# x stored by column tiles in 4 KB lines, first tile on two DMA queues, 40 dummy matmuls and an early gelu table load: a bidirectional RG-LRU layer on eight cores

**Profiler page.** How to read it: one execution, slowest core, us unless ns; L and a number is a source line. 1 busy time by engine, 2 the same in 40 slices (tenths; PEclk the granted TensorE clock), 3 DMA queues, 4 the chain that set the end, 5 groups by cost and what they waited for, 6 DMA issues and landing times.

```text
span 628.6 us, 7036 instructions; the slowest of 8 cores (620.9 to 628.6 us)
## 1 busy us (share of the span) xinstructions
PE 564.7 (90%) x2560; PEld 251.4 (40%) x2560; DVE 326.7 (52%) x284; ACT 281.7 (45%) x236; POOL 142.2 (23%) x189
## 2 busy tenths in 40 slices
PE   1779999999999999999999999819999999997950
PEld 0324444444444444444444444304444444443420
DVE  0314410002677777766777763254665665666861
ACT  3052012334777676777767634112333343342332
POOL 1106020000400010000000002213445444555542
PEclk9979999999999999999999999959999999999975
DMA  8999982002492223222321039870546654434421
GB/s 172 155 294 176 167 128 48 1 1 34 58 153 42 33 35 48 35 34 37 49 33 18 3 86 263 317 202 18 133 62 132 160 149 118 101 85 134 133 84 68
DMA packets 42450, 62.89 MB, mean 100 GB/s; under 512 B 19632, under 2 KB 19632, under 8 KB 42288
## 3 DMA queue, kind: packets, MB, share of 16 engines
q1 hardware_dynamic: 31904, 43.52, 26.0%
q0 software_dynamic: 10368, 18.88, 20.7%
q10 hardware_dynamic: 144, 0.04, 0.1%
HBM read 68.72 MB, written 8.39 MB: 123 GB/s over the span
## 4 chain that ended last, share of the span: by engine, by line
PE 77%; DMA 9%; DVE 5%; POOL 3%; issue 2%; ACT 2%; SPq 1%; DVEq 0%; POOLq 0%; ACTq 0%
PE psB L206 22%; PE psA L206 22%; PE psA L247 13%; PE psB L305 6%; PE psB L288 5%; DMA A<-x 4%; PE psA L197 3%; PE psB L197 3%; DMA A<-xn 2%; PE psB L247 2%; DVE A L416 2%; DMA A<-Wffn 1%; POOL A L786 1%; DMA A<-Wxf 1%; DVE A L436 1%
## 5 line engine op out<-in xcount | busy, mean ns | idle before, releaser
L206 PE MATMUL psB<-A 128*128 128x512 bf16 x640 | 141.4, 379 | 0.0
L206 PE MATMUL psA<-A 128*128 128x512 bf16 x640 | 141.4, 379 | 0.0
L247 PE MATMUL psA<-A 128*128 128x512 bf16 x448 | 100.8, 379 | 0.0
L206 PEld LDWEIGHTS psB<-A 128*128 128x128 bf16 x640 | 62.7, 98 | 75.5
L206 PEld LDWEIGHTS psA<-A 128*128 128x128 bf16 x640 | 62.6, 98 | 75.6
L305 PE MATMUL psB<-A 128*128 128x512 bf16 x240 | 58.7, 401 | 20.7 <-DVE A L391 15.3
L551 ACT ACTIVATE A<-A,dvec_sb 128x512 bf16<-128x512 f32 x32 | 22.9, 721 | 98.0 <-DVE A L401 97.9
L247 PEld LDWEIGHTS psA<-A 128*128 128x128 bf16 x448 | 43.8, 98 | 52.9
L373 DVE TENSOR_TENSOR A<-A 128x2048 f32<-128x2048 f32 x16 | 36.7, 2293 | 52.1 <-ACT A L541 52.1
L368 DVE TENSOR_SCALAR A<-A,dvec_sb 128x2048 f32<-128x2048 f32 x16 | 20.6, 1286 | 73.0 <-ACT A L536 72.7
L288 PE MATMUL psB<-A 128*128 128x512 bf16 x240 | 54.2, 379 | 0.9 <-DVE A L408 0.8
(11 more groups left out here) (63 smaller groups left out, 506.0 us busy)
## 6 DMA issues: line engine op xcount, KB each, us to landing
A<-x SPq DMA_DIRECT2D x16, 512.0 KB, 10.5
A<-x SPq DMA_DIRECT2D x32, 256.0 KB, 4.3
A<-xn SPq DMA_DIRECT2D x16, 512.0 KB, 5.2
out<-A SPq DMA_DIRECT2D x16, 512.0 KB, 5.2
A<-Wffn SPq DMA_DIRECT2D x8, 512.0 KB, 11.9
A<-Wxf POOLq DMA_DIRECT2D x8, 256.0 KB, 8.7
A<-Wxb POOLq DMA_DIRECT2D x8, 256.0 KB, 12.0
A<-Wgxf POOLq DMA_DIRECT2D x8, 256.0 KB, 4.0
```

The source lines that it names most:

```text
L206: last = e.matmul(ps[:, t * 512:(t + 1) * 512], wt[:, k * 128:(k + 1) * 128], mv[:, k * 2048 + t * 512: k * 2048 + (t + 1) * 512], start=k ...
L247: mm = e.matmul(ps, a4[:, c:c + 128], hv[:, k * 2048 + t * 512: k * 2048 + (t + 1) * 512], start=d == 0 and k == 0, stop=d == 1 and k == C ...
```

**Starting point.**

| | before |
|---|---|
| time, median of 3 runs | 629.65 us (629.33 to 629.68) |
| time of the profiled execution | 630.59 us |
| its span, slowest core (core 1) | 628.6 us |
| spans of the eight cores | 620.9 to 628.6 us |
| mean granted TensorE clock, by core | 0.961 to 0.967 |
| TensorE busy with matmuls | 564.7 us, 90% of the span |
| VectorE, ScalarE, GpSimd busy | 326.7, 281.7, 142.2 us |
| share of TensorE in the chain that ended last | 77% |
| share of loads of x in it | 4% |

**Reference program.**

```python
def _rglru(x, a_logit, Wx, Wgx, Wga, Wo, reverse):
    x = x @ Wx
    gate_x, gate_a = sigmoid(x @ Wgx), sigmoid(x @ Wga)
    a = gate_a * sigmoid(a_logit)
    xin = sqrt(1.0 - a * a) * (gate_x * x)
    h = linear_scan(a, xin, reverse)        # h[s] = a[s] * h[s-1] + xin[s]
    return h @ Wo

xg = gelu(x)
y  = (_rglru(xg, *fwd, reverse=False) + _rglru(xg, *bwd, reverse=True)) / 2 + x
x1 = layernorm(x + gelu(y) @ ld_W + ld_b + x)
f  = clip((x1 @ sign(W_ffn).T) * scale + bias, -100, 100)
out = layernorm(x1 + f)
```

**Patch.** The host lays x out as 128 partitions by 16384, tile by tile, so that one piece of a tile is one line of 4 KB in each partition where it was two lines of 2 KB. (The later loads of x for the residual stay at 2 KB lines, from the new layout.) Pieces 1 and 3 of the first tile are issued by ScalarE, 0 and 2 by SyncE. The second x tile waits for block 5 of Wxf instead of block 3, and the third has no wait of its own any more. VectorE clears 512 columns of A3, TensorE runs 40 matmuls on them into PSUM bank 7, and ScalarE takes a gelu of 8 of those columns, both before any of the real work.

```diff
-    x_hbm = nc.dram_tensor("x", [D, S], F32, kind="ExternalInput")
+    x_hbm = nc.dram_tensor("x", [128, CH * S], F32, kind="ExternalInput")
     def x_piece(t, kk):
-        return x_hbm.ap()[kk * 256:(kk + 1) * 256, t * 512:(t + 1) * 512].rearrange(
-            "(c p) s -> p c s", c=2)
+        return x_hbm.ap()[:, t * 4096 + kk * 1024: t * 4096 + (kk + 1) * 1024]
     def pe_program(e):
+        e.wait_ge(s_warm, 1)
+        for i in range(40):
+            e.matmul(bank(7), a3[:, 0:128], a3[:, 0:512], start=True, stop=True)
     def dve_program(e):
+        e.memset(a3[:, 0:512], 0.0).then_inc(s_warm, 1)
         e.memset(mhalf_sb.ap(), -0.5).then_inc(s_const, 1)
     def act_program(e):
+        e.dma_start(xs_ap(0, 1), x_piece(0, 1)).then_inc(d_x[1], 16)
+        e.dma_start(xs_ap(0, 3), x_piece(0, 3)).then_inc(d_x[3], 16)
         e.dma_start(vecs_sb.ap(), vecs_hbm.ap()).then_inc(d_vec, 16)
+        e.wait_ge(s_warm, 1)
+        e.activation(x1v(0)[:, 0:8], a3[:, 0:8], AF.Gelu_apprx_tanh).then_inc(s_pre, 1)
+        e.wait_ge(s_pre, 1)
     def sp_program(e):
-        for t in range(NT):
+        e.dma_start(xs_ap(0, 0), x_piece(0, 0)).then_inc(d_x[0], 16)
+        e.dma_start(xs_ap(0, 2), x_piece(0, 2)).then_inc(d_x[2], 16)
+        for t in range(1, NT):
             if t == 1:
-                e.wait_ge(d_wx[3], 16)
-            if t == 2:
-                e.wait_ge(d_wx[7], 16)
+                e.wait_ge(d_wx[5], 16)
             if t == 3:
-                e.wait_ge(d_x[7], 16)
                 e.wait_ge(s_xg, 4)
             for kk in range(4):
-                e.dma_start(pair(xs_ap(t, kk)), x_piece(t, kk)).then_inc(d_x[4 * t + kk], 16)
+                e.dma_start(xs_ap(t, kk), x_piece(t, kk)).then_inc(d_x[4 * t + kk], 16)
         def xd(u):
-            e.dma_start(xd_ap(u), x_hbm.ap()[o * 128:(o + 1) * 128, t * 512:(t + 1) * 512]
+            e.dma_start(xd_ap(u), x_hbm.ap()[:, t * 4096 + o * 512: t * 4096 + (o + 1) * 512]
                         ).then_inc(d_xd[u if u < 8 else u % 4], 16)
+def _x_tiles(xb):
+    return np.ascontiguousarray(
+        xb.reshape(4, 512, 8, 128).transpose(3, 0, 2, 1).reshape(128, 16384))
```

More of the change, by code:

```diff
@@ L138, in build_program @@
     d_out = [sem(f"d_out{i}") for i in range(4)]
+    s_warm = sem("s_warm")
     s_const = sem("s_const")
     s_pconst = sem("s_pconst")
+    s_pre = sem("s_pre")
     s_ae = sem("s_ae")
@@ L905 @@
     for b in range(B):
-        m = {"x": np.ascontiguousarray(x[b].T), "xn": np.ascontiguousarray(x[b]),
+        m = {"x": _x_tiles(x[b]), "xn": np.ascontiguousarray(x[b]),
              "vecs": vecs, "rows": rows}
```

**Estimate beforehand.** The prediction took loads to bound the kernel until about 39 us and TensorE after that. It summed 6 us from the second x tile and 1 us from the clock to 7 us, giving 622.6 us, range 618.5 to 627.5.

**Outcome.** Run time went down by 0.55%.

| | before | changed |
|---|---|---|
| time, median of 5 runs | 629.65 us (629.33 to 631.0) | 626.5 us (625.41 to 627.35) |
| ratio to before | | 0.9945, 95% interval 0.9928 to 0.9962 |
| profiled execution, its span | 630.59, 628.6 us | 625.41, 623.9 us (core 5) |
| spans of the eight cores, mean | 624.5 us | 620.9 us |
| mean granted clock, by core | 0.961 to 0.967 | 0.963 to 0.966 |

The kernel is faster by 0.55%, about 3 us where 7 were forecast. All times and ratios are of the fast executions; in some, whatever the kernel, the cores of one die show a lower granted clock and take longer, and those are left out. The ratios compare the executions of both kernels and can differ a little from the quotient of two medians. The two profiled executions lie 5.2 us apart, more than the medians (3.15 us).

A forecast was written before the change was run, and what follows sets the result against it.

The forecast's parts named there:

- The frame of the forecast: Whole kernel: loads bind until about 39 us, then TensorE runs back to back, so the second tile's gain carries to the end.
- the dummy matmuls and the early table: Start of the kernel: both lie ahead of weights still missing, so by themselves they were to give almost nothing.
- 6 us from the second tile: Second x tile: complete at 31 to 33 us instead of 38.0, 5 to 7 us gained, entered as 6.
- 1 us from the clock: 26 matmuls when TensorE resumes: 8.08 us against 5.6 at full clock; up to 2 us back, 1 counted.
- The first tile was to be in 3 to 5 us earlier: First x tile: two queues and lines twice as long, in 3 to 5 us earlier than 15.1 us.
- Block 5 of Wxf, for which the second tile now waits: Release of the second x tile: its issue was to stay near 22 us, with the tile then landing faster.
- three transfers stand in the chain: Chain to the second tile: first tile 12.55 us, block 3 of Wxf 6.38 us, second tile 13.63 us.
- The strongest way given for no gain: First tile limited by memory eight cores read, not lines: 629 us, or 631; chance of within 0.2% 0.09, slower 0.05.

**Why the gain was real, and less than half of what was forecast.**

The main cause of the measured gain is the new layout of x, with lines of 4 KB where they were 2 KB. With nothing else changed the kernel took 0.9954 (0.9940 to 0.9969) of the time before, and with the whole change 0.9945 (0.9928 to 0.9962). From about 18 us until the second x tile is in, the 16 DMA engines are busy nearly without a break, and a MB of x costs them 52 us of engine time in 4 KB lines against 59 us in lines of 2 KB (means of eight cores, 22 to 38 us; engine time is the time of the packets, summed over the 16 engines). The layout changes the addresses too. Later loads of x, which stay at 2 KB lines and have nothing beside them, cost 51 us per MB before and 50 us in the changed kernel, which speaks for the length and against the addresses; beside other loads the two were not told apart. On the mean of the eight cores the longer lines alone bring the second tile in at 34.5 us instead of 36.3. They also shorten the stretch in which TensorE has little to do: its next 26 matmuls then take 6.38 us instead of 7.75, nearer to the 5.8 us of its full clock.

The frame of the forecast held: up to about 39 us the loads set the pace, behind them TensorE runs back to back, and what the second tile gains the end gains too. In the six timed kernels the order of the end of the first 26 matmuls behind the second tile is nearly that of the times: 45.3 and 45.2 us for ratios of 1 and 0.9993, 42.1 to 43.0 for 0.9945 to 0.9954, 40.6 for 0.9925. That the dummy matmuls and the early table give next to nothing by themselves also held: without both the ratio is 0.9949 against 0.9945.

The forecast was 6 us from the second tile and 1 us from the clock. The second tile came 2.6 us earlier on the slowest core (35.3 against 38.0 us) and 2.2 us on the mean, and the clock gave nothing. Three terms were mis-sized, all in the same direction:

- The first tile was to be in 3 to 5 us earlier, an estimate for which the forecast gave no working. It was 0.9 us on the mean (14.4 to 13.5). The transfer itself did not get shorter: from the issue of the last piece to its landing it took 11.8 us before and 12.0 after. The piece is only issued 1.1 us earlier (at 1.5 instead of 2.6 us), because two engines now issue two pieces each where one issued four. The forecast treated the tile as alone on the DMA engines. With all of Wxf held back until the tile was in, it landed at 11.2 us: the three blocks of Wxf beside it take 2.4 us. The longer lines by themselves brought the first tile only 0.2 us (14.4 to 14.2); the second queue alone was not tried.
- Block 5 of Wxf, for which the second tile now waits, was expected near 22 us, as block 3 before. It came at 24.1 us on the slowest core and 23.0 on the mean, against 22.05 and 20.6 for block 3. So the second tile was released about 2.4 us later, and the forecast took that as zero. From the block to the tile it then took 4.7 us less on the mean (15.7 to 11.0), but 2.4 of that only made good the late start. Longer lines alone shortened this stretch by 1.9 us, the later start alone by 3.8 us. The later start gave back what it took: with only the waits changed, the ratio was 0.9993 (0.9980 to 1.0006).
- One microsecond was to come back from TensorE's clock. It gave 0.0: the 26 matmuls behind the second tile took 7.75 us before and 7.71 after. With the later start of the tile the last four blocks of Wxf are multiplied without a wait, so TensorE is done with the first tile at 29.96 us and has 1.80 us of work from 30 to 36.6 us; in the 5.4 us behind that the granted clock is 0.53 (slowest core). With the old waits put back the same 26 matmuls took 5.98 us and the kernel 0.9925 (0.9910 to 0.9940), though this interval overlaps that of the changed kernel. With five dummy matmuls in each of the three gaps instead, the 26 took 5.8 us on every core, and the granted clock stayed at 1.00 on the core shown. The Trainium skill, page "TensorE: Matmul & The Clock Gate", section "HAM oscillation — how this bites in real kernels", describes this as waiting for a load between short bursts, after which the next burst starts at half clock; the trace agrees, with three bursts of two matmuls and single waits of at most 1.63 us.

The step that failed, then, is the one from "three transfers stand in the chain" to "shorten the first and the rest follows": the gain forecast was taken from single transfers, and the engines were full across nearly all of them. Added up on the mean of the eight cores: first tile 0.9 us earlier, the wait for the block 3.3 us longer (6.2 to 9.5), from the block to the second tile 4.7 us shorter, the clock 0.0, together 2.3 us. The mean span over the timed executions fell by 2.1 us (623.2 to 621.2), which this accounts for. The slowest core, which is the metric, gained 3.15 us by the medians; where its remaining 0.8 us lies was not located. The mean span in the two profiled executions fell by 3.5 us, but the one of before, at 624.5 us, lies at the upper end of what this kernel shows (621.8 to 625.2).

The strongest way given for no gain was a first tile that memory read by eight cores at once limits, and not its lines. Its sign came true in good part, since the tile gained 0.9 us and the lines gave only 0.2 of it. What was shown to slow the tile are the blocks of Wxf beside it, 2.4 us; whether memory limits the 9.6 us that are left stays open. It did not bring the time back to 629 us, because the second tile gained from the longer lines all the same.

**What to carry to other kernels.**

Where the DMA engines are busy without a break, count engine time per byte over the whole stretch, not the length of single transfers in the chain: a new order can merely move the wait (0.9993 with the waits alone), while longer lines take work away (0.9954). A wait that orders loads better can still cost time if it leaves TensorE nothing to do for a few microseconds. Look at the granted clock right behind the gap, and try dummy matmuls there and not at the start, where TensorE waits for data that isn't due yet. Here they brought back the 26 matmuls behind the gap; the time of a complete kernel with them was not measured.

**What was not expected of the hardware.**

While the 16 engines were full, lines of 4 KB cost them 12% less time per byte than lines of 2 KB in the same stretch (52 against 59 us for a MB, summed over 16 engines, means of eight cores; 8% in its middle, 51 against 55 us). Loads in lines of 2 KB with nothing beside them cost 51 us, no more than the longer lines beside other loads. And 40 dummy matmuls that ended 0.9 us before the first real one were worth nothing measurable (0.9945 with, 0.9949 without), while 15 of them in the gaps 20 us later made the next 26 real ones 1.9 us faster.
